# A graph layer on one core: the chunk's copy and join one tile later, the one-hot of the next tile ahead of this tile's low part

## The chip, the core and the metric

The kernel runs on one core of one Trainium2 chip. The metric is the device time of one execution in microseconds (us); less is better. TensorE (PE), VectorE (DVE), ScalarE (ACT), GpSimd (POOL) and the DMA queues each work through an instruction stream of their own, and only semaphores hold them to one another.

## What is computed

A graph layer with 16 kinds of edges, followed by a mixture of experts. Cut to what matters here:

```python
def _L0_gnn_ref(h, weight, norm, src, dst, rel_type):     # h: 3125 x 256
    transformed = jnp.einsum('ni,rio->rno', h, weight)    # 16 relations
    msg = transformed[rel_type, src] * norm               # 53125 edges
    return jax.ops.segment_sum(msg, dst, num_segments=h.shape[0])
...
x = x + _L0_gnn_ref(_layernorm(x), L0_gnn_weight, edge_weight1, src, dst, edge_type_16)
x = x + _L0_ffn_ref(_layernorm(x)[None], ...)[0]
```

All is float32. The edges come sorted by their destination.

## The kernel before, in words

The kernel turns the sum round: it first adds up, for each relation and each destination node, the scaled rows of the source nodes, and multiplies that aggregate by the relation's weights afterwards. After a first stage (normalisation of the nodes, sorting keys of the edges) come 416 tiles of 128 edges. Three tiles make a chunk (`CT = 3`, 139 chunks), eleven chunks a super-chunk (`SC = 11`), so a super-chunk has 33 tiles, and there are 13 of them, the last with 20 tiles. Below, t counts all tiles, s the super-chunks, i the tiles of one super-chunk (0 to 32), c all chunks.

For every tile,

- POOL gathers 128 node rows from the table in HBM (L463) into one of eight buffers; the buffer is free when the low part of tile t-8 is done.
- ACT makes the high part `ghi` (L571): the row times the edge's weight, rounded to fp32r. It waits for the gather and, as there are four buffers, for the sum of tile t-4.
- DVE makes the one-hot of relation and node (`select`): `sel_first` for a chunk's first tile (L811, 448 columns), `sel_next` for its second and third (L813, 256 columns). There is one buffer for each of the three, so the one-hot of tile t waits for the sum of tile t-3 (L808).
- DVE makes the low part `glo` (`low_part`, L802): row times weight, less the high part.
- TensorE sums the tile (`sum_tile`): four matmuls (L1153, L1155, L1156) add high and low part times one-hot into the chunk's PSUM window. It waits for the low part of its tile alone; the order of DVE covers the one-hot.

When a chunk's three tiles are summed, ACT copies the window into the aggregate `agg` (`keep_chunk`, L588, for the first chunk of a super-chunk L586), and DVE adds the one node that the chunk shares with the one before (`join_chunk`, L831). Two PSUM windows take turns, so the first tile of chunk c waits for copy and join of chunk c-2. The place in the window is read from a table in SBUF into a register (`load_offset`, L576 on ACT, L819 on DVE): a TENSOR_LOAD and arithmetic in the engine's sequencer. The time at which copy and join stand in the loops of ACT and DVE is set by `EVAC_LAG`: with 1, chunk c's copy stands behind the high part of the next chunk's first tile, and the join behind that tile's low part.

The aggregate of super-chunk s is multiplied by the weights (`transform`, 64 matmuls, L1172) in slices of 4 to 6 that TensorE does behind tiles 3 to 30 of super-chunk s+1 (`TSTART = 3`, `TEND = 31`). Behind tiles 31, 32, 0, 1 and 2 there is no slice; behind no tile of the first super-chunk is there one. I call the stretch from tile 31 to tile 3 a seam. There, at tile 0, ACT copies the second half of the messages of super-chunk s-2 (`keep_messages`, L597), and DVE loads their first node (`first_node`, L842) and joins them (`join_messages`, L839; only from s = 3 on). TensorE transposes these messages behind tile 1 (`messages_up`, L1187), and behind tile 2's low part DVE adds them to x and takes statistics (`add_messages`, L848, L853, L857). Behind tiles 4 and 5 DVE takes steps of a reciprocal root (L871 to L876), behind tile 7 it normalises; TensorE transposes the result back behind tile 10, and ACT copies it at tile 11 (L563). At tiles 15 and 19 DVE loads and joins the first half of the messages of super-chunk s-1.

After the tiles come the rest of the transform, routing and the two expert layers, which the change doesn't touch.

Of the kernel before, what the change touches and what calls it, by code (L numbers as in the profile page):

```python
# [27 lines left out]
NTL = -(-N_EDGES // P)  # L28
# [20 lines left out]

GS, HS = 8, 4  # L50
TSTART, TEND = 3, 31
EVAC_LAG = 1

TG = 2 * P
NG = -(-NT * P // TG)
# [13 lines left out]
def chunk_tiles(c):  # L69
    return min(CT, NTL - c * CT)  # L70
# [25 lines left out]
def gnn_ffn(nc, x_in, src_in, dst_in, rel_in, norm_in, w_in, wr_in, br_in, w1_in, b1_in, w2_in, b2_in,  # L96
# [5 lines left out]
    with ctx:  # L102
# [14 lines left out]
        def sem(name):  # L117
            return ctx.enter_context(nc.semaphore(name))
# [123 lines left out]
        agg_copied, agg_joined, y_ready, acc_copied, acc_joined = (  # L242
            sem("agg_copied"), sem("agg_joined"), sem("y_ready"), sem("acc_copied"), sem("acc_joined"))
# [37 lines left out]
        def chunk_window(b, first, last):  # L281
            return psum[b][:, :, 0:N_RELS * CW].rearrange("p h (r n) -> p h r n", n=CW)[:, :, :, first:last]
# [246 lines left out]
        def _(act):  # L529
# [37 lines left out]
            def high_part(t):  # L567
                act.wait_ge(gathered[t % GS], 16 * (t // GS + 1))
                if t >= HS:
                    act.wait_ge(tile_summed, t - HS + 1)  # L570
                A.activation(ghi[:, t % HS, :], gath[:, t % GS, :], ACT.Copy, scale=norm_col[:, t:t + 1]  # L571
                             ).then_inc(ghi_ready, 1)
# [5 lines left out]
            def keep_chunk(c, off):  # L578
                s, i = divmod(c, SC)
                act.wait_ge(tile_summed, c * CT + chunk_tiles(c))  # L580
                if i == 0:
                    if s >= 2:
                        act.wait_ge(y_ready, KH * (s - 1))
                    else:
                        act.wait_ge(tails_zeroed, s + 1)
                    A.activation(agg[s % 2][:, :, :, 0:CW], chunk_window(c % 2, 0, CW), ACT.Copy).then_inc(agg_copied, 1)  # L586
                else:
                    A.activation(agg[s % 2][:, :, :, bass.ds(off + 1, CW - 1)], chunk_window(c % 2, 1, CW), ACT.Copy  # L588
                                 ).then_inc(agg_copied, 1)

# [31 lines left out]
            with act.Else():  # L622
                off = w0 = None
                for t in range(NTL):
                    s, i = divmod(t, SC * CT)
                    high_part(t)
                    c, j = divmod(t - EVAC_LAG, CT)
                    if c >= 0 and j == CT - 2:
# [75 lines left out]
        def _(dve):  # L704
# [95 lines left out]
            def low_part(t):  # L800
                dve.wait_ge(ghi_ready, t + 1)
                V.scalar_tensor_tensor(out=glo[:, t % HS, :], in0=gath[:, t % GS, :], scalar=norm_col[:, t:t + 1],  # L802
                                       in1=ghi[:, t % HS, :].bitcast(F32), op0=ALU.mult, op1=ALU.subtract
                                       ).then_inc(glo_ready, 1)

            def select(t):
                if t >= CT:
                    dve.wait_ge(tile_summed, t - CT + 1)  # L808
                j = t % CT
                if j == 0:  # L810
                    V.tensor_scalar(sel_first[:], iota[:], key_col[:, t:t + 1], None, ALU.is_equal)  # L811
                else:
                    V.tensor_scalar(sel_next[:, j - 1, :].rearrange("p (r n) -> p r n", n=WIN),  # L813
                                    iota[:].rearrange("p (r n) -> p r n", n=CW)[:, :, LO[j]:LO[j] + WIN],
                                    key_col[:, t:t + 1], None, ALU.is_equal)

            def load_offset(c):
                if c % SC:
                    return dve.value_load(off_row[0:1, c:c + 1], min_val=0, max_val=AW - CW)  # L819

            def join_chunk(c, off):
                s, i = divmod(c, SC)
                if i == 0:
                    return
                dve.wait_ge(tile_summed, c * CT + chunk_tiles(c))
                dve.wait_ge(agg_copied, c + 1)
                done = c - 1 - s
                if done:
                    dve.wait_ge(agg_joined, done)
                node = agg[s % 2][:, :, :, bass.ds(off, 1)]  # L830
                V.tensor_tensor(node, node, chunk_window(c % 2, 0, 1), ALU.add).then_inc(agg_joined, 1)  # L831

            def join_messages(s, h, w0):
                dve.wait_ge(y_ready, KH * s + h + 1)
                dve.wait_ge(acc_copied, KH * s + h + 1)
                if s >= 2:
                    dve.wait_ge(acc_joined, KH * (s - 2) + h + 1)
                node = acc[:, h, bass.ds(w0, 1)]
                V.tensor_tensor(node, node, bank[4 + h][:, 0:1], ALU.add).then_inc(acc_joined, 1)  # L839

            def first_node(s):
                return dve.value_load(w0_row[0:1, s:s + 1], min_val=0, max_val=N_NODES - 1)  # L842

            def add_messages(s):
                dve.wait_ge(acc_tp, tiles_before(s + 1))
                for i, t in enumerate(node_tiles(s)):
                    rows = slice(0, rows_of(t))
                    V.tensor_tensor(x[rows, t, :], x[rows, t, :], bank[6][rows, i * D:(i + 1) * D], ALU.add  # L848
                                    ).then_inc(x1_ready, 1)
                for i, t in enumerate(node_tiles(s)):  # L850
                    rows = slice(0, rows_of(t))
                    dve.wait_ge(x1_ready, t + 1)
                    V.bn_stats(stat[rows, i, :], x[rows, t, :]).then_inc(stat2_ready, 1)  # L853
                for i, t in enumerate(node_tiles(s)):
                    rows = slice(0, rows_of(t))
                    dve.wait_ge(stat2_ready, t + 1)
                    V.bn_aggr(mv2[rows, i, :], stat[rows, i, :]).then_inc(mv2_ready, 1)  # L857
# [21 lines left out]
            def normalise(s):  # L879
                for i, t in enumerate(node_tiles(s)):  # L880
                    rows = slice(0, rows_of(t))
                    V.tensor_scalar(xl[rows, t, :], x[rows, t, :], mv2[rows, i, 0:1], root[rows, 1, i:i + 1],
                                    ALU.subtract, ALU.mult).then_inc(xl_ready, 1)
# [47 lines left out]
                    normalise(s)  # L931
            with dve.Else():
                off = w0 = None
                for t in range(NTL):
                    s, i = divmod(t, SC * CT)
                    select(t)
                    low_part(t)
                    c, j = divmod(t - EVAC_LAG, CT)
                    if c >= 0 and j == CT - 2:
                        off = load_offset(c)  # L940
                    if c >= 0 and j == CT - 1:
                        join_chunk(c, off)
                    if s >= 2 and i == 15:
                        w0 = first_node(s - 1)
                    if s >= 2 and i == 19:
                        join_messages(s - 1, 0, w0)
                    if s >= 3 and i == 0:
                        w0 = first_node(s - 2)
                        join_messages(s - 2, 1, w0)
                    if s >= 2 and i == 2:  # L950
                        add_messages(s - 2)
                    if s >= 2 and i == 4:
                        reciprocal_root(s - 2, 0)
                    if s >= 2 and i == 5:
                        reciprocal_root(s - 2, 1)
                    if s >= 2 and i == 7:
                        normalise(s - 2)
                off = load_offset(NC - 1)
                join_chunk(NC - 1, off)
                w0 = first_node(NS - 2)  # L960
                join_messages(NS - 2, 1, w0)
                w0 = first_node(NS - 1)
                add_messages(NS - 2)
                reciprocal_root(NS - 2, 0)
                reciprocal_root(NS - 2, 1)
                normalise(NS - 2)
                for h in range(KH):
                    join_messages(NS - 1, h, w0)
                add_messages(NS - 1)
                reciprocal_root(NS - 1, 0)  # L970
                reciprocal_root(NS - 1, 1)
                normalise(NS - 1)
# [358 lines left out]
```

## Time and profile before

| what | value |
|---|---|
| three runs, median (lowest to highest) | 949.88 us (947.31 to 956.29) |
| the profiled execution | 944.0 us, its span 942.2 us |
| TensorE busy | 799.2 us, 85% of the span |
| DVE busy | 531.2 us, 56% |
| ACT busy | 401.9 us, 43% |
| POOL busy | 546.1 us, 58% |
| granted clock of TensorE, mean | 0.957 |
| tile sums of the first super-chunk begin | 53.65 us |
| first transform matmul | 98.84 us |
| seams of s = 2 to 12 | every 54.5 us from 144 us to 691 us |

All times are microseconds from the span's start. A row of a timeline has start, duration, engine, line, operation, output and inputs, how many instructions it merges, and in brackets how long the engine had been idle before it and what ended that. A row of waits has who waited at which line for whom, the total, how often, and the longest. The chain of waits is followed back from the end; in its window "issue" is time for which no engine's work is to blame by the records, and DVEq is DVE's sequencer. The granted clock is 1.00 at the upper level (2.4 GHz) and 0.50 at the lower (1.2 GHz).

### The profile page before, as it was taken

How to read it: one execution, taken by the hardware profiler on the slowest of the kernel's cores; microseconds unless marked ns; L12 is line 12 of the kernel's file. 1: busy time of each engine (PE TensorE's matmuls, PEld its weight loads, DVE VectorE, ACT ScalarE, POOL GpSimd, SP SyncE). 2: the span in 40 equal slices, each digit the busy share in tenths (PEclk: the TensorE clock that was granted, in tenths of full speed). 3: DMA queues.
4: the chain of work that ended last, by engine and by line, in shares of the span. 5: the costliest groups of instructions: out<-in, count | busy, mean ns of one | idle time of the engine just before them, and what ended most of it. 6: DMA issues, size and time to landing. Idle time of an engine off the chain costs nothing.

```text
span 942.2 us, 15033 instructions
## 1 busy us (share of the span) xinstructions
PE 799.2 (85%) x4691; PEld 713.3 (76%) x4691; DVE 531.2 (56%) x1515; ACT 401.9 (43%) x873; POOL 546.1 (58%) x548
## 2 busy tenths in 40 slices
PE   1056998989899898989989898998989949999993
PEld 0045887878788787878878787877878949999993
DVE  6546446464554646555564645556553155788874
ACT  1245445445434444444544444443433037444440
POOL 8377766656666566566656656565660013666654
PEclk9999899989999999999999999999999969999997
DMA  6833323222222222222223222222220410000000
GB/s 206 274 117 100 102 86 89 83 74 81 83 74 85 79 84 79 79 80 77 86 74 88 79 77 82 79 85 73 85 77 19 180 49 8 24 22 22 22 22 25
DMA packets 38270, 75.61 MB, mean 80 GB/s; under 512 B 7771, under 2 KB 22560, under 8 KB 38196
## 3 DMA queue, kind: packets, MB, share of 16 engines
q0 software_dynamic: 19968, 54.55, 19.8%
q1 hardware_dynamic: 18228, 20.18, 6.7%
q8 instruction: 33, 0.54, 0.2%
q14 instruction: 41, 0.34, 0.1%
HBM read 68.30 MB, written 6.40 MB: 79 GB/s over the span
## 4 chain that ended last, share of the span: by engine, by line
PE 72%; DVE 13%; issue 7%; ACT 2%; DMA 2%; POOL 1%; DVEq 1%; SPq 1%; ACTq 0%; POOLq 0%
PE bank L1172 34%; PE agg_ps L1156 9%; PE agg_ps L1155 8%; PE agg_ps L1153 6%; DVE glo L802 4%; PE agg_ps L1111 3%; PE agg_ps L1113 2%; PE agg_ps L1112 2%; PE bank L1112 2%; PE bank L1111 2%; PE bank L1113 2%; DVE sel_next L813 1%; PE bank L1187 1%; DVE x L848 1%; ACT acc L563 1%
## 5 line engine op out<-in xcount | busy, mean ns | idle before, releaser
L463 POOL DMA_INDIRECT gath<-table,idx_col x416 | 425.3, 1022 | 242.3 <-DVE glo L802 186.7
L1172 PE MATMUL bank<-agg,w 128*128 128x264 f32 (+1 forms) x1664 | 416.8, 382 | 0.2 <-issue 0.2
L1172 PEld LDWEIGHTS bank<-agg,w 128*128 128x128 f32 x1664 | 289.7, 191 | 32.0 <-ACT agg L588 0.6
L588 ACT ACTIVATE agg<-agg_ps 128x864 f32 x126 | 114.9, 912 | 297.7 <-PE agg_ps L1156 297.7
L1155 PE MATMUL agg_ps<-sel_next,ghi 128*128 128x256 f32 x554 | 197.3, 376 | 38.2 <-DVE glo L802 38.2
L802 DVE SCALAR_TENSOR_TENSOR glo<-gath,norm_col,ghi 128x256 fp32r<-128x256 f32 x416 | 198.6, 477 | 45.7 <-ACT ghi L571 45.3
L571 ACT ACTIVATE ghi<-gath,norm_col 128x256 fp32r<-128x256 f32 x416 | 181.0, 501 | 18.2 <-DMA gath<-table,idx_col 18.2
L831 DVE TENSOR_TENSOR agg<-agg,agg_ps 128x32 f32 x126 | 26.6, 211 | 241.5 <-issue 200.9
L1153 PE MATMUL agg_ps<-sel_first,ghi 128*128 128x448 f32 x278 | 122.0, 461 | 44.4 <-DVE glo L802 44.0
L1155 PEld LDWEIGHTS agg_ps<-sel_next,ghi 128*128 128x128 f32 x554 | 112.0, 202 | 60.8 <-DVE glo L802 50.5
L1156 PE MATMUL agg_ps<-sel_next,glo 128*128 128x256 f32 x554 | 152.1, 295 | 0.0
L1156 PEld LDWEIGHTS agg_ps<-sel_next,glo 128*128 128x128 f32 x554 | 112.7, 204 | 5.6
L813 DVE TENSOR_SCALAR sel_next<-iota,key_col 128x256 fp32r<-128x256 f32 x277 | 99.0, 357 | 5.7 <-PE agg_ps L1156 4.6
L1153 PEld LDWEIGHTS agg_ps<-sel_first,ghi 128*128 128x128 f32 x278 | 54.1, 195 | 61.5 <-DVE glo L802 56.3
L1038 DVE TENSOR_TENSOR g_lo<-g,g_hi 128x512 fp32r<-128x512 f32 x52 | 68.5, 1349 | 31.6 <-ACT g_hi L694 31.5
L1156 PE MATMUL agg_ps<-sel_first,glo 128*128 128x256 f32 x278 | 79.9, 287 | 0.0
L688 ACT ACTIVATE g<-agg_ps,b1s 128x256 f32<-128x256 f32 x104 | 43.1, 465 | 64.2 <-PE agg_ps L1113 59.3
L811 DVE TENSOR_SCALAR sel_first<-iota,key_col 128x448 fp32r<-128x448 f32 x139 | 62.3, 448 | 10.3 <-issue 7.2
L1111 PE MATMUL agg_ps<-xs_hi,w_lo 128*128 128x256 f32 x208 | 61.9, 298 | 2.5 <-ACT g L688 1.2
L1113 PE MATMUL agg_ps<-xs_hi,w_hi 128*128 128x256 f32 x208 | 60.6, 291 | 0.0
L1112 PE MATMUL agg_ps<-xs_lo,w_hi 128*128 128x256 f32 x208 | 60.6, 291 | 0.0
L1156 PEld LDWEIGHTS agg_ps<-sel_first,glo 128*128 128x128 f32 x278 | 54.6, 197 | 3.0
(163 smaller groups left out, 829.3 us busy)
## 6 DMA issues: line engine op xcount, KB each, us to landing
gath<-table,idx_col POOLq DMA_INDIRECT x416, 2.8
w<-in_L_gnn_weight_dram SPq DMA_DIRECT2D x8, 512.0 KB, 8.0
w_all<-in_L_ffn_W_dram SPq DMA_DIRECT2D x8, 512.0 KB, 7.7
out_dram<-o SPq DMA_DIRECT2D x12, 256.0 KB, 2.1
x<-in_x_dram SPq DMA_DIRECT2D x3, 768.0 KB, 5.8
table<-xl SPq DMA_DIRECT2D x3, 768.0 KB
w_raw<-in_L_ffn_W_dram SPq DMA_DIRECT2D x2, 512.0 KB, 4.2
x<-in_x_dram SPq DMA_DIRECT2D x1, 512.0 KB, 3.8
```

The lines of the kernel that those rows point to most:

```text
L463: V.indirect_dma_start(out=gath[:, t % GS, :], out_offset=None, in_=table, in_offset=bass.IndirectOffsetOnAxis(ap=idx_col[:, t:t + 1], axis=0)
L571: A.activation(ghi[:, t % HS, :], gath[:, t % GS, :], ACT.Copy, scale=norm_col[:, t:t + 1]).then_inc(ghi_ready, 1)
L588: A.activation(agg[s % 2][:, :, :, bass.ds(off + 1, CW - 1)], chunk_window(c % 2, 1, CW), ACT.Copy).then_inc(agg_copied, 1)
L802: V.scalar_tensor_tensor(out=glo[:, t % HS, :], in0=gath[:, t % GS, :], scalar=norm_col[:, t:t + 1], in1=ghi[:, t % HS, :].bitcast(F32), o ...
L813: V.tensor_scalar(sel_next[:, j - 1, :].rearrange("p (r n) -> p r n", n=WIN), iota[:].rearrange("p (r n) -> p r n", n=CW)[:, :, LO[j]:LO[j ...
L1111: mm(out_ap, a_lo, b_hi, start=first, stop=False)
L1112: mm(out_ap, a_hi, b_lo, start=False, stop=False)
L1113: return mm(out_ap, a_hi, b_hi, start=False, stop=last)
L1153: mm(chunk_window(b, 0, CW)[:, h], ghi[:, k, half], pick_all, start=True, stop=False)
L1155: mm(at_[:, h], ghi[:, k, half], pick, start=False, stop=False)
L1156: last = mm(at_[:, h], glo[:, k, half], pick, start=False, stop=end)
L1172: ins = mm(bank[4 + h][:, 0:n], w[:, r, kh, h * P:(h + 1) * P], agg[s % 2][:, kh, r, 0:n], start=rest == 0, stop=rest == KH * N_RELS - 1)
```

## The change

`EVAC_LAG` goes from 1 to 2, so copy and join of a chunk stand one tile later in the loops of ACT and DVE, and with them the two register loads. DVE makes the one-hot of tile t+1 ahead of the low part of tile t, with one extra one-hot ahead of the loop. The copy on ACT gets a wait for the copy before it (`agg_copied` at c), on ACT's own semaphore. Lines of the kernel after the change count one more from L588 on, and more from L935 on.

```diff
-EVAC_LAG = 1
+EVAC_LAG = 2
...
                 else:
+                    act.wait_ge(agg_copied, c)
                     A.activation(agg[s % 2][:, :, :, bass.ds(off + 1, CW - 1)], chunk_window(c % 2, 1, CW), ACT.Copy
                                  ).then_inc(agg_copied, 1)
...
                 off = w0 = None
+                select(0)
                 for t in range(NTL):
                     s, i = divmod(t, SC * CT)
-                    select(t)
+                    if t + 1 < NTL:
+                        select(t + 1)
                     low_part(t)
                     c, j = divmod(t - EVAC_LAG, CT)
```

DVE at the seam of s = 6, before. `sel_first` at the top is the one-hot of tile 0, and each L802 is a low part; the ISA rows hold waits or arithmetic of the sequencer.

```order
L811 TENSOR_SCALAR sel_first<-iota,key_col 128x448 [waits tile_summed]
L802 SCALAR_TENSOR_TENSOR glo<-gath,norm_col,ghi 128x256 [waits ghi_ready]
L831 ISA [waits agg_joined,agg_copied,tile_summed]
L831 TENSOR_TENSOR agg_82<-agg_82,agg_ps 128x32
L842 TENSOR_LOAD w_row
L842 ISA x2
L839 ISA [waits acc_joined,acc_copied,y_ready]
L839 TENSOR_TENSOR acc<-acc,bank 128x1
L813 TENSOR_SCALAR sel_next<-iota,key_col 128x256 [waits tile_summed]
L802 SCALAR_TENSOR_TENSOR glo<-gath,norm_col,ghi 128x256 [waits ghi_ready]
```

DVE at the same seam after the change, from the one-hot of tile 1 and the low part of tile 0 on.

```order
L814 TENSOR_SCALAR sel_next<-iota,key_col 128x256 [waits tile_summed]
L803 SCALAR_TENSOR_TENSOR glo<-gath,norm_col,ghi 128x256 [waits ghi_ready]
L820 TENSOR_LOAD off_row
L820 ISA x2
L843 TENSOR_LOAD w_row
L843 ISA x2
L840 ISA [waits acc_joined,acc_copied,y_ready]
L840 TENSOR_TENSOR acc<-acc,bank 128x1
L814 TENSOR_SCALAR sel_next<-iota,key_col 128x256 [waits tile_summed]
L803 SCALAR_TENSOR_TENSOR glo<-gath,norm_col,ghi 128x256 [waits ghi_ready]
L832 ISA [waits agg_joined,agg_copied,tile_summed]
L832 TENSOR_TENSOR agg_82<-agg_82,agg_ps 128x32
```

The chunk's join has moved from ahead of tile 1's low part to behind it, its register load now stands ahead of the one for the messages, and tile 1's one-hot has moved ahead of tile 0's low part.

ACT at the same seam, before, from the high part of tile 0 to the high part of tile 2 (L588 is the chunk's copy, L597 the copy of messages).

```order
L571 ACTIVATE ghi<-gath,norm_col 128x256 [waits tile_summed,gathered0]
L588 ISA [waits tile_summed]
L588 ACTIVATE agg_82<-agg_ps 128x32x27
L602 TENSOR_LOAD w_row
L602 ISA x2
L597 ISA [waits y_ready]
L597 ACTIVATE acc<-bank 128x263
L571 ACTIVATE ghi<-gath,norm_col 128x256 [waits tile_summed,gathered1]
L571 ACTIVATE ghi<-gath,norm_col 128x256 [waits tile_summed,gathered2]
```

ACT after the change, over the same tiles.

```order
L571 ACTIVATE ghi<-gath,norm_col 128x256 [waits tile_summed,gathered0]
L576 TENSOR_LOAD off_row
L576 ISA x2
L603 TENSOR_LOAD w_row
L603 ISA x2
L598 ISA [waits y_ready]
L598 ACTIVATE acc<-bank 128x263
L571 ACTIVATE ghi<-gath,norm_col 128x256 [waits tile_summed,gathered1]
L589 ISA [waits agg_copied,tile_summed]
L589 ACTIVATE agg_82<-agg_ps 128x32x27
L571 ACTIVATE ghi<-gath,norm_col 128x256 [waits tile_summed,gathered2]
```

The chunk's copy has moved behind the copy of messages and the high part of tile 1.

## Rows read from the trace of the kernel before

**Rows 1.** The page, chain that ended last, by engine.
```profile
PE 72%; DVE 13%; issue 7%; ACT 2%; DMA 2%; POOL 1%; DVEq 1%; SPq 1%; ACTq 0%; POOLq 0%
```
**Rows 2.** Waits, 100 to 690 us: total, times, longest.
```profile
PE agg_ps L1155 <- DVE glo L802: 24.0, 20, 2.4
PE agg_ps L1153 <- DVE glo L802: 23.1, 20, 1.6
```
**Rows 3.** Timeline of TensorE at the seam of s = 6.
```profile
359.02 0.28 PE L1156 MATMUL agg_ps<-sel_next,glo 128*128 128x256 f32 x1
...
360.57 0.28 PE L1156 MATMUL agg_ps<-sel_first,glo 128*128 128x256 f32 x1
363.00 0.58 PE L1155 MATMUL agg_ps<-sel_next,ghi 128*128 128x256 f32 x1 [2.16 <-DVE glo L802]
...
367.54 0.47 PE L1153 MATMUL agg_ps<-sel_first,ghi 128*128 128x448 f32 x1 [1.60 <-DVE glo L802]
```
**Rows 4.** Timeline of ACT at the same seam.
```profile
360.04 0.89 ACT L588 ACTIVATE agg<-agg_ps 128x864 f32 x1 [1.43 <-PE agg_ps L1156]
```
**Rows 5.** Chain of waits in order of time, same seam: start, us, what.
```profile
361.12 0.21 DVE agg L831
...
362.00 0.15 DVE acc L839
362.16 0.40 DVE sel_next L813
362.56 0.40 DVE glo L802
...
365.12 0.75 DVE x L848 x2
...
366.75 0.34 DVE sel_first L811
```
**Rows 6.** Line 842, 360 to 364 us: durations in ns, first and last start.
```profile
L842 DVEq TENSOR_LOAD <-w_row x1: 311/311/311, 361.1 to 361.1; - x1
L842 DVEq FUSED_REGOPS  x1: 190/190/190, 361.5 to 361.5; - x1
```
**Rows 7.** Stretches: length, busy by engine, PEclk (granted clock), DMA share, GB/s.
```profile
143.90:149.90 6.00, 3.28 (x20) 2.54 (x19) 4.34 (x15) 4.37 (x9) 4.48 (x6) 1.00 0.31 89
...
363.00:366.00 3.00, 2.93 (x12) 2.64 (x12) 1.49 (x5) 0.03 (x1) 2.15 (x2) 0.50 0.28 87
```
**Rows 8.** Timelines of TensorE and DVE at the seam of s = 2.
```profile
146.31 0.38 PE L1155 MATMUL agg_ps<-sel_next,ghi 128*128 128x256 f32 x1 [1.35 <-DVE glo L802]
...
149.20 0.47 PE L1153 MATMUL agg_ps<-sel_first,ghi 128*128 128x448 f32 x1 [1.35 <-DVE glo L802]
...
147.31 0.42 DVE L848 TENSOR_TENSOR x<-x,bank 128x256 f32<-128x256 f32 x1 [0.25 <-PE bank L1187]
```
**Rows 9.** Timeline, tile 16 of s = 7.
```profile
444.92 0.39 PE L1155 MATMUL agg_ps<-sel_next,ghi 128*128 128x256 f32 x1 [0.28 <-DVE glo L802]
```
**Rows 10.** Timeline, end of the first super-chunk.
```profile
90.64 0.21 DVE L831 TENSOR_TENSOR agg<-agg,agg_ps 128x32 f32 x1 [1.24 <-issue]
...
91.78 1.20 POOL L463 DMA_INDIRECT gath<-table,idx_col  x1 [0.30 <-DVE glo L802]
...
97.66 0.58 PE L1153 MATMUL agg_ps<-sel_first,ghi 128*128 128x448 f32 x1
```
**Rows 11.** Line 463, 91.7 to 97.7 us: from issue to landing.
```profile
DMA to landing us min/median/max: 2.7/2.9/3.0
```
**Rows 12.** Chain of waits in order of time: transform matmuls at either clock.
```profile
99.04 1.23 PE bank L1172 x3
...
423.41 1.33 PE bank L1172 x6
```
**Rows 13.** Timeline of DVE, tiles 5 and 6 of s = 7.
```profile
424.68 0.16 DVE L874 TENSOR_TENSOR root<-root 128x2 f32<-128x2 f32 x1
...
425.92 0.45 DVE L811 TENSOR_SCALAR sel_first<-iota,key_col 128x448 fp32r<-128x448 f32 x1
```

## The prediction

> **What bounds the kernel now.** I read the chain of waits first, then who waits for whom, then the timeline of one seam between two super-chunks, engine by engine. The chain lies on TensorE for 72% of the span, on VectorE (DVE) for 13% and in "issue" for 7% [rows 1]: TensorE sets the pace, except where the chain leaves it. From 100 to 690 us the waits put 24.0 + 23.1 us of its idle time on DVE's low part, in 2 x 20 gaps [rows 2]. I call the 33 tiles of super-chunk s tiles 0 to 32. Slices of the previous super-chunk's transform stand behind tiles 3 to 30 and hide DVE's work; tiles 31, 32, 0, 1, 2 have none behind them, and there the gaps are.
>
> The seam at 359 us (s = 6) shows how. Tile 31 ends at 359.30 and tile 0 at 360.85; tile 1 starts only at 363.00, after 2.16 us idle, and tile 3 at 367.54, after 1.60 us [rows 3]. The first gap is this chain: ScalarE (ACT) copies the finished chunk, 360.04 to 360.93 [rows 4]; the join starts at 361.12, a register load and its arithmetic follow, the join of messages at 362.00, then tile 1's one-hot and low part, 362.16 to 362.96 [rows 5]. Both engines hold tile 1's operands back behind the copy. The second gap is another chain: transposes end, DVE runs add, statistics and aggregate from 365.12, then tile 3's one-hot at 366.75 and its low part [rows 5].
>
> **The change, part by part.** No instruction is added but one wait on ACT for its own previous copy, done long before; busy times stay. I work the seam at 359 us through in the new order.
>
> 1. Tile 0's low part now stands behind tile 1's one-hot, which waits for tile 31: end 359.30, plus 0.10 to be seen, 0.26 from a one-hot's start to the low part's start and 0.48 for the low part is 360.14 (in the rows the one-hot at 362.07 to 362.16 and the low part take 0.8 together up to 362.96 [rows 5]). Tile 0 starts at about 360.24 instead of 359.94 and ends, with its 0.91, at 361.15. Cost 0.3.
>
> 2. Two register loads, not one, stand between tile 0's low part and the join of messages. One load is 0.31, its arithmetic 0.19 [rows 6], with the steps between them 0.57 up to the next; from the load's start at 361.1 to the join of messages at 362.00 was 0.86 [rows 5, 6]. They start when the sequencer has sent off tile 0's low part, about 359.55, so the join of messages is at 359.55 + 0.57 + 0.86 = 360.98. This wait adds nothing to its queue that the copy did not: ACT's copy of messages no longer stands behind the chunk's copy. Tile 1's one-hot and low part follow to 361.78; ACT has made its high part before the copy. Tile 1 starts at about 361.86 instead of 363.00: gap 0.71 instead of 2.16, 1.14 earlier.
>
> 3. The chunk's copy itself still starts at tile 32's end, 360.04 [rows 4], and the join now comes after tile 1's low part, hidden under tile 1. Tile 2's operands follow at about 362.8, before the transposes end.
>
> 4. The second chain stays. From tile 1's start to the add was 2.12 (363.00 to 365.12) [rows 3, 5], at the low clock: TensorE was granted 0.50 from 363 to 366 [rows 7]. At the full clock the seam at 146 us needs 1.00 with two transposes instead of four [rows 8], so about 1.25. From the add to tile 3 was 2.42; the narrow one-hot instead of the wide one saves 0.08. Tile 3 thus starts 1.14 + 0.08 = 1.2 earlier if the clock falls as now, and 2.1 earlier if it does not.
>
> The seam of s = 2 has no join of messages; its gaps are 1.35 and 1.35 at the full clock [rows 8]. Without a load in the way tile 1 follows tile 0 directly; the 0.3 of step 1 goes off, and the add waits for tile 1: 1.2 earlier.
>
> In mid-super-chunk, 10 of the 20 waits of the first kind are not seams: 24.0 less 1.35, seven seams of 2.15 and two of the longest, 2.4, leaves 2.8 us [rows 2]. Such a one is tile 16 at 444.92, 0.28 late because one-hot and low part stood behind the join and a load [rows 9]. In the new order they stand ahead of them: 2.8 us go. The gap at tile 12, of the other 20, hangs on ACT's transposes and stays.
>
> The first super-chunk has no transform behind any tile; every chunk pays the same chain (DVE idle 1.24 for the join at 90.64). But the gathers bound it too: tile 36's was issued at 91.78, lands 2.9 later, and with 0.5 for the high and 0.6 for the low part the tile could start at 95.8; it started at 97.66 [rows 10, 11]. Bounds: 0, if the low clock or the gathers take it back, and 4, if the gathers also come faster; I take 1.6, just under the supply's 1.8.
>
> What hides the rest: between tile t-2's end and tile t lie two slices of at least 4 x 0.222 [rows 12] and a tile of 0.75, 2.5 us; one-hot and low part need 0.9 of it. A join that waits for the copy takes 0.6 more, the longer set of root steps 1.24 (424.68 to 425.92) [rows 13]. Without this cover a tile would lose what lies over 2.5.
>
> Sum: 10 seams (s = 3 to 12) x 1.22 = 12.2, s = 2 1.2, mid-super-chunk 2.8, first super-chunk 1.6: 17.8. The profiled execution took 944.0 (span 942.2), so 926.2. The three runs' median, 949.88, lies 0.6% above the profiled one; I take the same 17.8 from it: 932.
>
> **The clock.** The trace shows the clock at its upper level through the seam with gaps of 1.35 [rows 7, 8] and at the lower one after the gap of 2.16 [rows 3, 7]. The new gaps are 0.71 and then 1.7 (1.6 as now, plus what a quicker tile 2 leaves): the first should leave the clock up, the second lies between the two cases. If the lower level stays where it is, the sum holds. If it comes a seam later, it lies on the transform, whose matmuls then take 0.41 instead of 0.222 (3 in 1.23, 6 in 1.33) [rows 12]: 3 us at 0.50 lose 1.4.
>
> The Trainium skill ("TensorE: Matmul & The Clock Gate", "What's actually happening") says that the half rate is the default and that recent work of TensorE releases it, so what counts is how busy the engine has been. The rows agree so far, and the rule tells against this change where a gap shifts the low stretch onto the transform: the sum would then be 12.2 instead of 17.8, and 26.2 if no stretch is low.
>
> **The rivals.**
> - A, the clock stays up at all ten seams: each gives 2.06, so 20.6 + 5.6 = 26.2, 923.7. For it: the shorter first gap. Against it: the second gap grows.
> - B, the low stretch moves behind the second gap onto the transform: 10 x (2.06 - 1.4) + 5.6 = 12.2, 937.7. For it: a gap of 1.7 is above 1.35. Against: it would have to come at nearly every seam.
> - C, the change does not shorten the first gap: each of the two loads costs on the path what the one cost, 0.86, counted from the low part's end at 360.14. Then the join of messages is at 361.9, tile 1 at 362.8, and the 0.2 is noise: only 5.6 remains, 944.3. Against it: the load is the sequencer's own work (DVEq in its row), and tile 0's low part lies beside it [rows 6].
> - D, slower: DVE's lead over TensorE, three tiles so far, becomes two, since tile t's low part stands behind a wait for tile t-2. If the copy comes late (ACT's next high part is now ahead of it, and waits for a gather), the join delays the next pair, and once this passes the 2.5 us of cover, TensorE waits in every chunk. A loss of 0.3 in each of 110 chunks is 33, less the 17.8: 965. It decides from 2.5 us between a tile's end and the low part two tiles on; I reckon 2.1 at worst.
>
> **How the numbers follow.** Forecast 0.44, A 0.26, B 0.13, C 0.10, D 0.07. The forecast's own range is 926 to 938 (clock mixed over the seams, first super-chunk 0 to 4). The range of 917 to 944 takes in A with the first super-chunk's 4, B and most of C; it leaves out D. A measurement of this kernel can tell about 1% from no change, here 940.4. Faster by more: the forecast, A and most of B, 0.80; within 1%: C and the rest of B, 0.14; slower: most of D, 0.06.
>
> **What would show it.** Right: in the seam's timeline TensorE's gap ahead of tile 1 is under 1 us and the one ahead of tile 3 still 1.5 to 2; DVE's idle time ahead of the join in the first super-chunk falls from 1.24 [rows 10] to under 0.6; the gaps at tile 16 are gone. Step 1 is wrong if tile 0 doesn't start 0.3 late, step 2 if the join of messages is later than the low part plus 0.9. The clock's rows at 363 to 370 tell the forecast from A and B. The whole is wrong if TensorE waits for the low part behind tiles 3 to 30.

## The result and the profile after

The change made the kernel faster: 917.62 us, median of four runs (914.67 to 917.74), beside 948.6 (945.01 to 956.29) for the kernel before. The ratio is 0.966, 95% interval 0.959 to 0.972. The profiled execution took 917.74 us, its span 915.9, against 944.0 and 942.2: 26.3 less. The forecast took 17.8 off. The medians differ by 31.0, since the profiled execution of the kernel before was a quick one; what follows accounts for the profiled pair.

The page, chain that ended last, by engine (answers to [rows 1]):

```profile
PE 77%; DVE 11%; ACT 3%; DMA 3%; issue 3%; POOL 1%; SPq 1%; ACTq 0%; DVEq 0%; POOLq 0%
```

TensorE's share rose from 72 to 77% and "issue" fell from 7 to 3%. Waits from 100 to 690 us, as in [rows 2]; the first two lines are TensorE, the third DVE:

```profile
PE agg_ps L1156 <- DVE glo L803: 31.0, 32, 1.9
PE agg_ps L1158 <- DVE glo L803: 8.1, 11, 1.0
DVE sel_next L814 <- PE agg_ps L1159: 118.2, 192, 1.4
```

Second and third tiles of a chunk (L1158, before the change L1155) waited 24.0 us in 20 places and now wait 8.1 in 11, all in seams. First tiles (L1156, before L1153) wait 31.0 in 32 places instead of 23.1 in 20: the gaps ahead of tiles 3 and 12 are still there, and tile 0 has got one. The third line is the new order at work: DVE now waits at the one-hot for a sum of TensorE.

Timeline of TensorE at the seam of s = 6, as in [rows 3]: last matmul of tile 31, last of tile 32, first of tile 0, last of tile 0, first of tile 1, first of tile 3, first transform matmuls.

```profile
349.57 0.29 PE L1159 MATMUL agg_ps<-sel_next,glo 128*128 128x256 f32 x1
...
350.05 0.28 PE L1159 MATMUL agg_ps<-sel_next,glo 128*128 128x256 f32 x1
350.70 0.47 PE L1156 MATMUL agg_ps<-sel_first,ghi 128*128 128x448 f32 x1 [0.37 <-DVE glo L803]
...
351.33 0.28 PE L1159 MATMUL agg_ps<-sel_first,glo 128*128 128x256 f32 x1
352.26 0.38 PE L1158 MATMUL agg_ps<-sel_next,ghi 128*128 128x256 f32 x1 [0.65 <-DVE glo L803]
...
355.79 0.47 PE L1156 MATMUL agg_ps<-sel_first,ghi 128*128 128x448 f32 x1 [1.88 <-DVE glo L803]
...
356.54 1.27 PE L1175 MATMUL bank<-agg,w 128*128 128x264 f32 x5
```

The 2.16 ahead of tile 1 became 0.65, the 1.60 ahead of tile 3 became 1.88, and 0.37 is new ahead of tile 0. From tile 31's end (349.86) to tile 3's start it was 8.24 and is 5.93.

DVE at the same seam, as in [rows 5]:

```profile
349.89 0.35 DVE L814 TENSOR_SCALAR sel_next<-iota,key_col 128x256 fp32r<-128x256 f32 x1 [0.35 <-PE agg_ps L1159]
350.16 0.48 DVE L803 SCALAR_TENSOR_TENSOR glo<-gath,norm_col,ghi 128x256 fp32r<-128x256 f32 x1
351.39 0.15 DVE L840 TENSOR_TENSOR acc<-acc,bank 128x1 f32 x1 [0.74 <-issue]
351.46 0.35 DVE L814 TENSOR_SCALAR sel_next<-iota,key_col 128x256 fp32r<-128x256 f32 x1
351.72 0.48 DVE L803 SCALAR_TENSOR_TENSOR glo<-gath,norm_col,ghi 128x256 fp32r<-128x256 f32 x1
352.12 0.20 DVE L832 TENSOR_TENSOR agg<-agg,agg_ps 128x32 f32 x1
...
353.48 0.75 DVE L849 TENSOR_TENSOR x<-x,bank 128x256 f32<-128x256 f32 x2 [0.40 <-PE bank L1190]
```

Tile 1's one-hot waits for tile 31; behind it come tile 0's low part, 0.74 of "issue" (the two register loads), the join of messages, and tile 1's operands. The chunk's join (L832) is now behind these. The copy on ACT stands where it stood, behind the end of tile 32 [rows 4]:

```profile
350.46 0.89 ACT L589 ACTIVATE agg<-agg_ps 128x864 f32 x1 [0.17 <-PE agg_ps L1159]
```

Stretches, as in [rows 7]: the seam of s = 6, the 3.5 us of transform behind it, and the 3.5 us of transform behind the seam of s = 5. The granted clock is the third number from the right.

```profile
349.40:356.50 7.10, 4.20 (x28) 3.45 (x27) 5.57 (x20) 4.58 (x9) 4.36 (x5) 1.00 0.31 92
356.50:360.00 3.50, 3.50 (x22) 3.14 (x21) 3.14 (x15) 0.51 (x1) 2.70 (x3) 1.00 0.27 77
...
303.20:306.70 3.50, 3.50 (x13) 2.92 (x12) 2.53 (x13) 0.51 (x1) 2.69 (x3) 0.57 0.25 75
```

Before, every one of the ten seams of s = 3 to 12 had a low stretch in it (granted 0.82 over a seam, 0.75 in the first), here the seam of s = 6:

```profile
358.83:368.28 9.45, 5.67 (x30) 4.76 (x28) 5.99 (x21) 4.46 (x9) 5.69 (x6) 0.82 0.25 75
```

Now nine are at 1.00 throughout and the first at 0.95; but behind four of them (s = 3, 5, 8, 11) the transform begins at the lower clock, as in the third row above. Before, it did so behind s = 3 alone.

Where the 26.3 us are, by the two timelines, stage by stage. A seam here runs from the end of the last transform matmul behind tile 30 to the start of the first behind tile 3, and a transform stretch is what lies between two seams:

| stage | before | after | difference | in the forecast |
|---|---|---|---|---|
| start to the first tile sum | 53.65 | 55.01 | +1.4 | 0 |
| first tile sum to the first transform matmul | 45.19 | 42.52 | -2.7 | -1.6 |
| seam of s = 2 | 7.04 | 5.78 | -1.3 | -1.2 |
| ten seams of s = 3 to 12 | 95.2 | 73.1 | -22.1 | -12.2 |
| eleven transform stretches | 494.8 | 494.2 | -0.6 | -2.8 |
| the rest | 246.3 | 245.3 | -1.0 | 0 |

### The profile page after: what moved, and what is told of

It reads as the page before. It is cut to its first block, busy times and chain, and to the rows that moved or that the text cites. A ratio compares the mean times of both kernels' runs of the same rounds, so it can differ in the third digit from the quotient of the medians.

```text
span 915.9 us, 15159 instructions
## 1 busy us (share of the span) xinstructions
PE 787.7 (86%) x4691; PEld 706.2 (77%) x4691; DVE 565.7 (62%) x1515; ACT 409.8 (45%) x873; POOL 528.9 (58%) x548
## 4 chain that ended last, share of the span: by engine, by line
PE 77%; DVE 11%; ACT 3%; DMA 3%; issue 3%; POOL 1%; SPq 1%; ACTq 0%; DVEq 0%; POOLq 0%
PE bank L1175 39%; PE agg_ps L1159 9%; PE agg_ps L1156 7%; PE agg_ps L1158 6%; PE agg_ps L1114 3%; DVE glo L803 3%; PE agg_ps L1116 2%; PE agg_ps L1115 2%; PE bank L1116 2%; PE bank L1115 2%; PE bank L1114 2%; DMA gath<-table,idx_col 2%; DVE x L849 1%; DVE xl L737 1%; ACT ghi L571 1%
## 5 line engine op out<-in xcount | busy, mean ns | idle before, releaser
L463 POOL DMA_INDIRECT gath<-table,idx_col x416 | 408.1, 981 | 233.9 <-DVE glo L803 189.5
L571 ACT ACTIVATE ghi<-gath,norm_col 128x256 fp32r<-128x256 f32 x416 | 189.1, 502 | 50.4 <-DMA gath<-table,idx_col 28.4
L1158 PE MATMUL agg_ps<-sel_next,ghi 128*128 128x256 f32 x554 | 193.8, 372 | 15.4 <-DVE glo L803 15.2
L814 DVE TENSOR_SCALAR sel_next<-iota,key_col 128x256 fp32r<-128x256 f32 x277 | 102.5, 370 | 127.2 <-PE agg_ps L1159 124.7
L1156 PE MATMUL agg_ps<-sel_first,ghi 128*128 128x448 f32 x278 | 121.9, 460 | 52.3 <-DVE glo L803 31.9
L1159 PE MATMUL agg_ps<-sel_next,glo 128*128 128x256 f32 x554 | 147.2, 288 | 0.0
L1158 PEld LDWEIGHTS agg_ps<-sel_next,ghi 128*128 128x128 f32 x554 | 108.2, 195 | 31.4 <-DVE glo L803 23.9
L1159 PEld LDWEIGHTS agg_ps<-sel_next,glo 128*128 128x128 f32 x554 | 108.6, 196 | 7.1
L1156 PEld LDWEIGHTS agg_ps<-sel_first,ghi 128*128 128x128 f32 x278 | 53.7, 193 | 68.6 <-DVE glo L803 41.8
L812 DVE TENSOR_SCALAR sel_first<-iota,key_col 128x448 fp32r<-128x448 f32 x139 | 69.9, 503 | 30.8 <-PE agg_ps L1159 18.7
L832 DVE TENSOR_TENSOR agg<-agg,agg_ps 128x32 f32 x126 | 26.5, 210 | 52.6 <-issue 35.7
L1114 PE MATMUL bank<-w_hi,g_lo 128*128 128x256 f32 x200 | 56.7, 283 | 0.0
```

Source lines behind the costliest of these rows:

```text
L463: V.indirect_dma_start(out=gath[:, t % GS, :], out_offset=None, in_=table, in_offset=bass.IndirectOffsetOnAxis(ap=idx_col[:, t:t + 1], axis=0)
L1114: mm(out_ap, a_lo, b_hi, start=first, stop=False)
L1156: mm(chunk_window(b, 0, CW)[:, h], ghi[:, k, half], pick_all, start=True, stop=False)
L1158: mm(at_[:, h], ghi[:, k, half], pick, start=False, stop=False)
L1159: last = mm(at_[:, h], glo[:, k, half], pick, start=False, stop=end)
```

## The experiments

Theory at the start: the gain comes from both engines' copy and join leaving the path to tile 1, and what lies above the forecast is the clock. Rivals: the order of the one-hots gives the gain; or one engine's lag alone gives it. For the first runs the one constant was split in three, and the change itself is `2, 2, 1`. Every kernel of this section keeps ACT's new wait for its previous copy, also those with ACT's lag at 1.

**Copy and join later, one-hots as before (lag_only).**

```diff
-EVAC_LAG = 2
+ACT_LAG, DVE_LAG, AHEAD = 2, 2, 0
...
-                    if t + 1 < NTL:
-                        select(t + 1)
+                    if t + AHEAD < NTL:
+                        select(t + AHEAD)
```

> Copy and join one tile later on both engines, one-hot of tile t directly ahead of its own low part as before the change. Theory (both engines' copy and join held tile 1's operands back; the order of the one-hots matters little): about the time of the changed kernel, 917 plus or minus 4, seam gap ahead of tile 1 about 0.6 us and no delay of 0.35 ahead of tile 0. Rival (the one-hot made ahead frees DVE): most of the gain is gone, 935 or more, with gaps near 2 us ahead of tile 1.

Measured 904.52 us, ratio 0.957 (0.953 to 0.961), span 899.3. My theory had 917: a miss, and a better kernel than the whole change. Its seam of s = 6 (one of the two with a low stretch, here from tile 3 on), TensorE: last matmul of tile 31, first of tiles 0, 1 and 3.

```profile
340.27 0.28 PE L1160 MATMUL agg_ps<-sel_next,glo 128*128 128x256 f32 x1
...
340.88 0.37 PE L1157 MATMUL agg_ps<-sel_first,ghi 128*128 128x448 f32 x1
...
341.86 0.38 PE L1159 MATMUL agg_ps<-sel_next,ghi 128*128 128x256 f32 x1 [0.17 <-DVE glo L803]
...
345.49 0.53 PE L1157 MATMUL agg_ps<-sel_first,ghi 128*128 128x448 f32 x1 [1.58 <-DVE glo L803]
```

DVE at the same place:

```profile
339.99 0.48 DVE L803 SCALAR_TENSOR_TENSOR glo<-gath,norm_col,ghi 128x256 fp32r<-128x256 f32 x1
340.99 0.16 DVE L840 TENSOR_TENSOR acc<-acc,bank 128x1 f32 x1 [0.52 <-ACT acc L598]
341.06 0.35 DVE L814 TENSOR_SCALAR sel_next<-iota,key_col 128x256 fp32r<-128x256 f32 x1
```

Tile 0's low part starts at 339.99, ahead of tile 31's end at 340.55; in the changed kernel it starts 0.30 after that end, since the one-hot ahead of it waits for tile 31. The loads move with it. The one for the messages, on DVE's sequencer, durations in ns and starts, first here, then in the changed kernel:

```profile
L843 DVEq TENSOR_LOAD <-w_row x1: 314/314/314, 340.1 to 340.1; - x1
```
```profile
L843 DVEq TENSOR_LOAD <-w_row x1: 314/314/314, 350.5 to 350.5; - x1
```

Here it is 0.45 ahead of tile 31's end, there 0.64 behind it, and what the join of messages waits for last is ACT here, "issue" there. Counted from tile 31's end, tile 1 starts at 1.31 instead of 2.40 and tile 3 at 4.94 instead of 5.93. So the one-hot ahead costs 1.0 us in each seam, 9.9 over the ten (63.2 instead of 73.1). Another 4.3 lie in the transform stretches (two begin at the low clock instead of four), 0.8 in the first super-chunk, and 1.3 in the start, ahead of everything that differs. The intervals of the two ratios (0.959 to 0.972 for the change) overlap a little; the seams tell the two kernels apart.

**The one-hots alone (ahead_only), and ACT's lag alone (act_lag_only).**

```diff
-ACT_LAG, DVE_LAG, AHEAD = 2, 2, 1
+ACT_LAG, DVE_LAG, AHEAD = 1, 1, 1    # ahead_only
+ACT_LAG, DVE_LAG, AHEAD = 2, 1, 0    # act_lag_only
```

> One-hot of tile t+1 ahead of the low part of tile t, copy and join at their old places. Theory: the join still waits for the copy ahead of tile 1's low part, so the gap ahead of tile 1 stays at 2.1 us or more and the time is that of before, 949 plus or minus 4. Rival (the one-hot made ahead is what helps): 935 or less.

> Copy one tile later on ACT alone; join and one-hots of DVE as before. Theory: DVE's join still waits for the copy ahead of tile 1's low part, whose start doesn't change: 947 plus or minus 4, gap ahead of tile 1 still about 2.1 us. Rival (ACT's copy ahead of the high part was the only obstacle): 925 or less.

Measured 952.63 us, ratio 1.008 (1.005 to 1.011), and 953.15, ratio 1.005 (1.001 to 1.008). Neither part gains, both lose a little. With the one-hots alone the ten seams take 95.3 (95.2 before): the gap ahead of tile 1 is 1.85 instead of the 2.1 that I expected, and 0.22 stands ahead of tile 0 instead. With ACT's lag alone DVE's join still stands ahead of tile 1's operands and waits for the copy; the gap ahead of tile 1 is unchanged:

```profile
369.47 0.58 PE L1159 MATMUL agg_ps<-sel_next,ghi 128*128 128x256 f32 x1 [2.15 <-DVE glo L803]
```

**DVE's lag alone, with and without the one-hots (dve_part_only, dve_lag_only).**

```diff
-ACT_LAG, DVE_LAG, AHEAD = 2, 2, 1
+ACT_LAG, DVE_LAG, AHEAD = 1, 2, 1    # dve_part_only
+ACT_LAG, DVE_LAG, AHEAD = 1, 2, 0    # dve_lag_only
```

> Join one tile later and one-hots ahead on DVE; ACT's copy at its old place. Theory: tile 1's high part stands behind copy and copy of messages on ACT, so its low part comes at about 362.2 instead of 362.96 on the seam's clock of before; gap ahead of tile 1 about 1.4 us instead of 2.15, clock up at most seams, 935 plus or minus 6. Rival (DVE's order was the only obstacle): 917 plus or minus 4.

> Join one tile later on DVE alone; copy on ACT and one-hots as before the change. Theory (both engines hold tile 1 back, and the one-hot made ahead costs about 1 us at a seam): tile 1's high part still waits behind ACT's copy, so about 927, gap ahead of tile 1 near 1.2 us. Rival (ACT's place doesn't matter once DVE's join is later): 905 plus or minus 4.

Measured 935.25 us, ratio 0.988 (0.985 to 0.992), a third of what the change gives, and 931.88, ratio 0.979 (0.971 to 0.988), half of what both lags give. The seam of s = 6 in the second of them, ACT's copy, DVE's join of messages, and TensorE's tile 1:

```profile
353.71 0.89 ACT L589 ACTIVATE agg<-agg_ps 128x864 f32 x1 [1.42 <-PE agg_ps L1160]
...
355.09 0.15 DVE L840 TENSOR_TENSOR acc<-acc,bank 128x1 f32 x1 [1.54 <-ACT acc L598]
...
355.95 0.39 PE L1159 MATMUL agg_ps<-sel_next,ghi 128*128 128x256 f32 x1 [1.44 <-DVE glo L803]
```

DVE is early now, and its join of messages waits 1.54 for ACT's copy of messages, which still stands behind the copy of the chunk. Most of its seams take 7.85 us (9.46 before, 6.15 to 6.5 with both lags). ACT's lag is thus worth something only once DVE's is there, and DVE's only half without ACT's: ACT alone nothing, DVE alone 18 us, ACT on top of DVE 27 more (931.88 to 904.52, in different batches; 22 by the ratios). Nor does the one-hot ahead cost much as long as ACT comes last: the ten seams take 80.8 with it and 79.8 without.

**The clock by itself.** Unread matmuls on weights that are already in SBUF are put into TensorE's gaps ahead of tiles 1 and 3 of the kernel before (warm_before), and ahead of tile 3 of the changed one (warm_t3). They change nothing that is read and give DVE no time.

```diff
+if s >= 3 and i == 1:   # 9 here; 6 at i == 3
+    pe.wait_ge(xlt_ready, KH * tiles_before(s - 2))
+    for _ in range(9):
+        mm(bank[7][:, 0:D], w[:, 0, 0, 0:P], w[:, 1, 0, :], start=True, stop=True)
 sum_tile(t)
```

> The kernel before with matmuls that no one reads in both gaps of the seams of s = 3 to 12 (9 ahead of tile 1, 6 ahead of tile 3; they add 2.0 and 1.3 us of TensorE work into gaps of 2.15 and 1.6). Theory (in the old order the clock falls after the first gap and makes tile 1, the transposes and tile 2 slower by 0.87 ahead of DVE's add): the clock stays up, seams fall from 9.46 to about 8.6, time 938 to 941. Rival (DVE's chain sets the seam whatever the clock): 947 plus or minus 3. If the second gap grows beyond the filler the clock falls on the transform instead and less is won.

> The changed kernel with 7 matmuls that no one reads in the gap ahead of tile 3 of the seams of s = 3 to 12 (1.55 us into a gap of 1.88). Theory (four seams lose 1.65 us each because the low clock lies on the transform behind this gap): no low stretch behind these seams, 911 plus or minus 2. Rival (the low stretches cost nothing because something else sets the pace): 917.5 plus or minus 2.

Measured 951.88 us, ratio 1.001 (0.998 to 1.005), and 920.42, ratio 0.967 (0.959 to 0.975). I had mis-sized the fillers. TensorE's row of the nine ahead of tile 1 in the first kernel:

```profile
306.31 4.05 PE L1246 MATMUL bank<-w 128*128 128x256 f32 x18
...
310.01 0.47 PE L1159 MATMUL agg_ps<-sel_next,ghi 128*128 128x256 f32 x1
```

Each is two records and 0.45 us (4.05 by nine), where I had reckoned with one, so the nine outlast the gap and tile 1 waits for them; the seams are 10.38 instead of 9.46. In the second kernel seven of them lengthen the seams to 8.03. In both the clock stays up at every seam, but the totals say nothing. So with fewer: four and three (warm_before_short), and three (warm_t3_short).

> The kernel before with fewer matmuls that no one reads in the two gaps of the seams of s = 3 to 12: 4 ahead of tile 1 and 3 ahead of tile 3. One of them takes 0.45 us in the earlier trace with fillers, so 1.8 us go into the gap of 2.15 and 1.35 into that of 1.6. Theory (the low clock after the first gap makes the way from tile 1 to DVE's add 0.82 longer, 2.12 instead of 1.30): seams of 8.6 to 8.7 instead of 9.46, 0.8 to 0.9% faster than before. Rival (the clock costs nothing at the seam): the same time as before.

> The changed kernel with 3 matmuls that no one reads ahead of tile 3 of the seams of s = 3 to 12, 1.35 us into a gap of 1.88. Theory (four of ten seams lose 1.65 us to a low stretch on the transform behind this gap): seams stay at 7.16, transforms all at 44.5, 911 plus or minus 2. Rival (the stretches cost nothing): 917.5 plus or minus 2.

Measured 936.84 us, ratio 0.991 (0.988 to 0.994), and 909.68, ratio 0.963 (0.960 to 0.965). TensorE at the seam of s = 6 of the first, and that seam as a stretch:

```profile
357.20 1.89 PE L1246 MATMUL bank<-w 128*128 128x256 f32 x8
359.52 0.38 PE L1159 MATMUL agg_ps<-sel_next,ghi 128*128 128x256 f32 x1 [0.43 <-DVE glo L803]
...
361.01 1.46 PE L1250 MATMUL bank<-w 128*128 128x256 f32 x6
363.15 0.47 PE L1157 MATMUL agg_ps<-sel_first,ghi 128*128 128x448 f32 x1 [0.69 <-DVE glo L803]
```
```profile
355.30:364.00 8.70, 7.56 (x44) 6.16 (x43) 6.14 (x21) 4.46 (x9) 5.83 (x6) 1.00 0.29 83
```

DVE's chain is as long as before (tile 1 starts 3.70 after tile 31's end in both), but the granted clock is 1.00 and the seams take 8.56 instead of 9.46: the low stretch costs 0.9 us in each, here shown with nothing but the unread matmuls added. In the second kernel the seams are those of the changed kernel (7.16) and all eleven transform stretches take 43.8 to 44.5, with no low stretch:

```profile
301.80:305.30 3.50, 3.50 (x22) 3.14 (x21) 3.12 (x15) 0.51 (x1) 2.73 (x3) 1.00 0.26 75
```

Its span is 909.8 instead of 915.9, 6.1 less; four stretches of 46.15 (one of 45.79) had been 6.2 longer than 44.5. The intervals of the two ratios overlap, so the parts carry this, not the totals.

**A better version.** lag_only, with the addition of messages one tile later, where a slice of the transform hides it, and the first node's register load far ahead (lag_best); then also the root's steps, the normalisation and ACT's copies of the result later (lag_spread).

```diff
+if s >= 2 and i == 25:
+    w0n = first_node(s - 1)
...
-w0 = first_node(s - 2)
-join_messages(s - 2, 1, w0)
-if s >= 2 and i == 2:     # add_messages
+join_messages(s - 2, 1, w0n)
+if s >= 2 and i == 3:
```
```diff
-if s >= 2 and i == 4:     # reciprocal_root; its second part 5, normalise 7, ACT 11
+if s >= 2 and i == 5:     # second part 7, normalise 8, ACT 12
```

> Copy and join one tile later on both engines, one-hots as before the change, and DVE adds the messages to x behind tile 3's low part instead of tile 2's, so tile 3 doesn't wait for it; the first node of the messages is loaded at tile 25 of the super-chunk before. Theory (the gap of 1.5 to 1.9 ahead of tile 3 is DVE's add and statistics in front of the low part, and the low stretches follow it): 904.5 less 10 x 1.6 and less 3 for the clock, 885 plus or minus 4. Rival (the same work delays tile 4 instead and the gap only moves): 902 plus or minus 4.

Measured 895.37 us, ratio 0.940 (0.932 to 0.948): between theory and rival. The seams went to 4.6 us, but the transform stretches grew from 44.5 to 45.7; DVE's work is a tile later and TensorE now waits for its low part at tiles 5 and 6 (0.15 and 0.30 behind this seam), the first row here in the seam, the second at tile 5:

```profile
343.63 0.39 PE L1160 MATMUL agg_ps<-sel_next,ghi 128*128 128x256 f32 x1 [0.31 <-DVE glo L803]
...
348.35 0.39 PE L1160 MATMUL agg_ps<-sel_next,ghi 128*128 128x256 f32 x1 [0.15 <-DVE glo L803]
```

> As the earlier version with the add of messages behind tile 3's low part, and DVE's root steps behind tiles 5 and 7 instead of 4 and 5, its normalisation behind tile 8 instead of 7, and ACT's copies of the transposed tokens behind the high part of tile 12 instead of tile 11. Theory (the gaps left there, 0.2 + 0.3 ahead of tiles 5 and 6 and 0.79 ahead of tile 12, hang on these steps): 895.4 less 11 x 0.8 to 1.3, so 881 to 887. Rival (the steps only move their gaps to later tiles): 894 plus or minus 3.

Measured 873.53 us, ratio 0.925 (0.921 to 0.928), better than expected. One seam and the transform stretch behind it:

```profile
331.20:335.80 4.60, 4.27 (x29) 3.48 (x29) 3.64 (x12) 3.62 (x7) 3.69 (x4) 1.00 0.22 62
335.80:379.40 43.60, 43.60 (x244) 38.84 (x243) 26.58 (x87) 21.26 (x48) 29.60 (x31) 1.00 0.33 94
```

TensorE is busy for all 43.60 us of the stretch, tile 12 included. What each of the moved steps gives by itself was not run. This is the fastest of the kernels run, 44 us below the changed one (in different batches; 39 by the ratios).

## Why the prediction was right in the chain and wrong in the sum

- **What bounds the kernel, and step 1: right.** Tile 0 was to start 0.94 after tile 31's end; it did at 0.84 (350.70 less 349.86). It is the price of the one-hot ahead, but only the visible part of it, see below.
- **Step 2: right.** The join of messages was to come 1.68 after tile 31's end and came at 1.53, tile 1 at 2.56 and came at 2.40; before it was 3.70. Rival C, which let the two loads keep the gap, is refuted by the 0.65 ahead of tile 1. dve_lag_only and act_lag_only show that the gap hung on both engines.
- **Step 3: right.** The copy starts 0.13 after tile 32's end (350.33), and the join follows tile 1's low part (352.12) and holds nothing on the way to tile 1.
- **Step 4: its chain right, its clock wrong.** The term that failed is "1.2 earlier if the clock falls as now", which the sum took ten times. Tile 3 starts 2.31 earlier at s = 6 (8.24 to 5.93); the other case of the same sentence said 2.1. From tile 1's start to the add it is 1.22 (352.26 to 353.48), and the full clock was to give 1.25. Over the ten seams 2.21 was gained in each instead of 1.22: 0.9 is the clock (see below) and 1.3 the chain, where I had 1.22. That is rival A in the seams. The sum let the low stretch stay ahead of the add, though my own reading of the clock was that a first gap of 0.71 should leave it up. The low stretch had followed the gap of 2.16; with 0.65 in its place, where one came, it came behind the second gap, and there it fell on the transform, behind four seams of ten. That is rival B, four times: a stretch there cost 1.65 (46.15 less 44.5), where I had 1.4. By my own terms, A in ten seams and B in four gives 26.2 - 4 x 1.4 = 20.6; most of the 5.7 that are left lie in the transform stretches (3.4) and the seams (1.5).
- **The clock as the cause** of the 0.9 per seam and of the four long stretches was argued in the prediction and is shown by warm_before_short and warm_t3_short: matmuls in a gap, and nothing else, take both away. The Trainium skill ("TensorE: Matmul & The Clock Gate", "What's actually happening") holds that recent work of TensorE releases the half rate; the runs agree (granted 1.00 instead of 0.82 over a seam whose gaps were filled). Why it comes behind some seams and not others stays open: the gaps at s = 5, with a low stretch, and at s = 6, without, are the same within 0.02 (0.35, 0.65, 1.88 and 0.37, 0.65, 1.88). The length of a gap, by which I weighed B, does not decide it either: at s = 2 gaps of 1.35 and 1.35 left the clock up before, but in dve_part_only gaps of 0.19, 1.17 and 1.17 had the low stretch from tile 3 on, in the seam (first row) and behind it:

```profile
143.30:150.88 7.58, 5.05 (x26) 3.92 (x26) 5.78 (x20) 4.47 (x9) 5.68 (x6) 0.86 0.32 91
150.88:154.38 3.50, 3.50 (x12) 2.88 (x12) 1.88 (x9) 0.00 (x0) 1.89 (x2) 0.50 0.37 108
```

- **The seam of s = 2: right in its size**, -1.3 for -1.2, and tile 1 follows tile 0 directly; but the add does not wait for tile 1, it follows tile 2's low part on DVE without a gap (144.49), and tile 2 got a gap of 0.46.
- **Mid-super-chunk: right places, half the size.** The ten gaps of [rows 2] are gone. I priced them by the idle time in brackets, 2.8 in all. Where low stretches are left out, a transform stretch fell from 45.0 to 44.5, 5.8 over the eleven; the table shows only 0.6 because the four low stretches of now take 6.2 back and the one of before 1.0. A place with such a gap and one without, TensorE before the change; each time a slice of the transform and the first two matmuls of a tile:

```profile
334.15 1.05 PE L1172 MATMUL bank<-agg,w 128*128 128x264 f32 x4
335.46 0.39 PE L1155 MATMUL agg_ps<-sel_next,ghi 128*128 128x256 f32 x1 [0.25 <-DVE glo L802]
335.68 0.28 PE L1156 MATMUL agg_ps<-sel_next,glo 128*128 128x256 f32 x1
...
336.04 1.05 PE L1172 MATMUL bank<-agg,w 128*128 128x264 f32 x4
336.73 0.48 PE L1155 MATMUL agg_ps<-sel_next,ghi 128*128 128x256 f32 x1
337.04 0.28 PE L1156 MATMUL agg_ps<-sel_next,glo 128*128 128x256 f32 x1
```

  Without a gap the tile's second matmul starts 1.00 after the slice does (336.04 to 337.04), with one 1.53 (334.15 to 335.68). The place costs 0.53, though its bracket says 0.25: matmuls overlap, so a row of TensorE lasts longer than its share of the stream and covers part of the gap. I should have compared starts.
- **First super-chunk: right in kind**, 2.7 for 1.6, within the bounds of 0 to 4. DVE's idle time ahead of the join fell from 1.24 [rows 10] to 0.45, and the gathers became a bound, which they were not before: ten waits in the view of 53 to 98 us after the change, none in it before. The join of the chunk of [rows 10], and that wait:

```profile
90.06 0.21 DVE L832 TENSOR_TENSOR agg<-agg,agg_ps 128x32 f32 x1 [0.45 <-PE agg_ps L1159]
```
```profile
ACT ghi L571 <- DMA gath<-table,idx_col: 7.8, 10, 0.9
```

- **Rival D, refuted.** TensorE waits for the low part behind no tile of 3 to 30 but tile 12, where it did before. What the one-hot ahead does cost lay elsewhere. Step 1 gave it 0.3 per seam; against lag_only it is 1.0, because the loads that stand behind tile 0's low part are held as well. The 2.4 from tile 31's end to tile 1 contained that, so the forecast of the whole was not hurt; the reason that one half of the change takes back part of what the other gives (917.62 beside 904.52) was missed.
- **From the profiled execution to the median: wrong.** The 932 took over that the median lay 5.9 above the profiled execution (949.88 and 944.0). After the change the two are the same (917.62 and 917.74), so of the 14.4 between 932 and 917.62, 8.5 lie in the sum and 5.9 here. What the other executions of the kernel before spend the 5.9 on isn't shown: only one was profiled.

With start-up and the tail, 1.4 longer and 1.0 shorter in these two executions, in stages that the change doesn't touch, the ledger closes: 26.3.

## What to carry to other kernels

When a copy on one engine and a join on another both stand ahead of an operand, moving one alone gains nothing or half: follow every engine's stream to the operand that is late. Don't let an engine that runs ahead meet a wait early: everything in its stream behind the wait, register loads too, loses its lead. Price a gap between matmuls by starts, not by its bracket, and where a gap goes, ask what the clock did behind it.

## What the runs showed of the hardware that I had not expected

- A matmul of the weights, 128x256, shows as two records and takes 0.45 us at the upper clock (18 records in 4.05 us). The transform's do too: the page has 1664 rows for 13 x 64 matmuls, so that the slices of 4 to 6 in its timeline are of two or three matmuls.
- A register load cost nothing where the sequencer ran ahead, and stood on the path where a semaphore wait ahead of it held it: 0.74 of "issue" ahead of the join of messages in the changed kernel, none with the one-hots in the old order, where the same load of 0.31 started 1.1 earlier, counted from tile 31's end.
- The time to the first tile sum, ahead of everything that was changed, differed between profiled executions from 53.4 to 56.0 us, so a difference of 1 or 2 us in a span needs its stage.
